# The first cross-attention of a two-layer Perceiver block, in pairs of steps, with the rotation's halves exchanged by DMA

**Trace summary.** How to read it: one execution, slowest core, us unless ns; L and a number is a source line. 1 busy time by engine, 2 the same in 40 slices (tenths; PEclk the granted TensorE clock), 3 DMA queues, 4 the chain that set the end, 5 groups by cost and what they waited for, 6 DMA issues and landing times. The chain is left out here.

```text
span 803.9 us, 12141 instructions; the slowest of 8 cores (780.1 to 803.9 us)
## 1 busy us (share of the span) xinstructions
PE 768.8 (96%) x4398; PEld 613.9 (76%) x4398; DVE 555.0 (69%) x1097; ACT 409.4 (51%) x721; POOL 227.8 (28%) x238
## 2 busy tenths in 40 slices
PE   7998999999999999999999999999989989978897
PEld 6576888888888888888888888887766456656844
DVE  5668778869968988986997996776566533313432
ACT  3456556665756676675577664765312422310231
POOL 2543234234324334432433432432023100000000
PEclk9887888889999999999999999999999999989999
DMA  8310010020001001001002002000059996992910
GB/s 253 104 53 1 1 53 7 2 60 7 1 19 42 8 8 52 8 8 54 8 1 61 7 1 60 2 8 7 8 125 305 314 313 213 311 311 75 316 58 4
DMA packets 56203, 65.29 MB, mean 81 GB/s; under 512 B 14968, under 2 KB 48200, under 8 KB 56016
## 3 DMA queue, kind: packets, MB, share of 16 engines
q1 hardware_dynamic: 56144, 64.52, 26.8%
HBM read 64.38 MB, written 0.13 MB: 80 GB/s over the span
## 5 line engine op out<-in xcount | busy, mean ns | idle before, releaser
L454 POOL TENSOR_TENSOR keys<-kcos,ksin 128x512 f32<-128x512 f32 x128 | 167.7, 1311 | 320.3 <-DVE ksin L618 320.3
L525 ACT ACTIVATE p_hi<-clipped 128x512 fp32r<-128x512 f32 x128 | 81.1, 633 | 182.6 <-DVE clipped L627 182.6
L821 PEld LDWEIGHTS ps<-qblk,keys 128*128 128x128 f32 x1024 | 138.7, 199 | 14.8 <-DVE p_lo L635 1.9
L821 PE MATMUL ps<-qblk,keys 128*128 128x128 f32 x1024 | 141.7, 284 | 1.2 <-POOL keys L454 1.2
L627 DVE TENSOR_SCALAR clipped<-ps 128x512 f32<-128x512 f32 x128 | 87.8, 686 | 61.7 <-PE ps L821 60.9
L213 PE MATMUL ps<-zT_hi,wk_hi 128*128 128x512 f32 x256 | 115.7, 452 | 1.1 <-DVE zT_lo L651 0.7
L213 PE MATMUL ps<-p_hi,z_hi 128*128 128x512 f32 x256 | 105.0, 410 | 3.4 <-DVE p_lo L635 2.4
L214 PE MATMUL ps<-p_lo,z_hi 128*128 128x512 f32 x256 | 103.8, 405 | 0.0
L215 PE MATMUL ps<-p_hi,z_lo 128*128 128x512 f32 x256 | 103.8, 405 | 0.0
L215 PE MATMUL ps<-zT_hi,wk_lo 128*128 128x512 f32 x256 | 103.4, 404 | 0.0
L214 PE MATMUL ps<-zT_lo,wk_hi 128*128 128x512 f32 x256 | 103.3, 404 | 0.0
(11 more groups left out here) (334 smaller groups left out, 968.2 us busy)
## 6 DMA issues: line engine op xcount, KB each, us to landing
room<-in_ctx SPq DMA_DIRECT2D x11, 1024.0 KB, 7.1
x_rawT<-in_ctx_T SPq DMA_DIRECT2D x8, 1024.0 KB, 11.4
up_a<-in_L_ffn_w SPq DMA_DIRECT2D x8, 512.0 KB, 10.7
down_a<-in_L_ffn_w SPq DMA_DIRECT2D x8, 512.0 KB, 11.8
x_raw<-in_ctx SPq DMA_DIRECT2D x4, 1024.0 KB, 12.9
up_a<-in_L_ffn_W SPq DMA_DIRECT2D x3, 1024.0 KB, 14.6
down_a<-in_L_ffn_W SPq DMA_DIRECT2D x3, 1024.0 KB, 13.8
up_c<-in_L_ffn_W SPq DMA_DIRECT2D x3, 1024.0 KB, 15.6
```

Source lines behind the costliest of these rows:

```text
L454: nc.gpsimd.tensor_tensor(out=keys[u % 2][:, t % HALF, (t // HALF) * HS:(t // HALF + 1) * HS], in0=kcos[t % 2][:], in1=ksin[t % 2][:], op= ...
L525: nc.scalar.activation(p_hi[n % NH][:], clipped[n % 2][:], ACT.Exp, scale=DH ** -0.5)
L821: last = nc.tensor.matmul(score_ps[t % 2][:, j * P:(j + 1) * P], keys[u % 2][:, j, t * P:(t + 1) * P], qblk[u % 2][:, j].rearrange("p a n ...
```

**Old kernel.**

| | us |
|---|---|
| median of 3 runs (lowest, highest) | 807.56 (806.3, 886.48) |
| the profiled execution | 805.6 |
| its span on the slowest core, core 1 | 803.9 |
| spans of the eight cores | 798.0, 803.9, 782.2, 785.5, 784.7, 780.1, 789.8, 784.6 |
| granted TensorE clock of the eight cores | 0.955, 0.957, 0.989, 0.991, 0.992, 0.992, 0.983, 0.994 |

**Computes.**

```python
b, n, _ = latents.shape
lat = layer_norm(latents, ln_lat_g, ln_lat_b)
ctx = layer_norm(context, ln_ctx_g, ln_ctx_b)
q = (lat @ Wq).reshape(b, n, HEADS, DHEAD).transpose(0, 2, 1, 3)
k, v = jnp.split(ctx @ Wkv, 2, axis=-1)          # both then split into heads
k = apply_rope(k, cos, sin)                      # [x1*cos - x2*sin, x2*cos + x1*sin]
attn = jnp.einsum('bhnd,bhsd->bhns', q, k) * DHEAD ** (-0.5)
attn = jax.nn.softmax(jnp.clip(attn, -11.0, 11.0), axis=-1)
out = jnp.einsum('bhns,bhsd->bhnd', attn, v).transpose(0, 2, 1, 3).reshape(b, n, INNER)
return out @ Wo + bo
```

**Change tried.** TensorE takes the work by pairs of steps: two score groups (now two steps ahead), the turning of a context part, two key projections (now twelve steps ahead), two weightings. ScalarE no longer swaps halves: VectorE multiplies the projected key in PSUM by a sine table whose sign sits on the other half, and two DMAs move the halves of the product across into `ksin_moved`. GpSimd takes over the split of `p_lo`, which now reads `clipped` in SBUF, where the second exponential is written in place; the score bank in PSUM comes free with the clip. The context is normed by ScalarE, with a shift made by VectorE. The context is loaded in halves, and the steps of the denominators are spread over the unit. The order of the small jobs (`TURN_AT`, `NORM_AT`, values, output) moves with it.

```diff
+    NC = 3
     ksin = [sb(f"ksin{i}", [P, HS], own) for i in range(2)]
-    kcos = [sb(f"kcos{i}", [P, HS], own) for i in range(2)]
+    ksin_moved = [sb(f"ksin_moved{i}", [P, HS], own) for i in range(2)]
+    kcos = [sb(f"kcos{i}", [P, HS], own) for i in range(NC)]
-    AHEAD = 2
+    FIRST = 10
+    AHEAD = 4
...
+    def keys_in(n):
+        if n < 0:
+            return ()
+        return range(*(min(FIRST + 2 * i, i + ST + AHEAD, UNITS * ST) for i in (n, n + 1)))
...
# SyncE
+            def move_halves(m):
+                sp.wait_ge(key_read, m + 1)
+                if m >= 2:
+                    sp.wait_ge(key_ready, m - 1)
+                for i in range(2):
+                    to, of = slice(64 * i, 64 * i + 64), slice(64 - 64 * i, 128 - 64 * i)
+                    sp.dma_start(ksin_moved[m % 2][to], ksin[m % 2][of]).then_inc(key_moved[m % 2], 16)
...
# GpSimd
+            def split(n):
+                pool.wait_ge(exp_done, n + 1)
+                if n >= NH:
+                    pool.wait_ge(mix_mm, n - NH + 1)
+                nc.gpsimd.tensor_tensor(out=p_lo[n % NH][:], in0=clipped[n % 2][:], in1=p_hi[n % NH][:].bitcast(F32),
+                                        op=ALU.subtract).then_inc(p_split, 1)
...
             for u in range(UNITS):
+                for t in range(0, ST, 2):
+                    n = u * ST + t
+                    for m in (*keys_in(n - 2), *keys_in(n - 1)):
+                        add_key(m)
+                    for i in (n + 2, n + 3):
+                        if i < UNITS * ST:
+                            split(i)
+                    if t == 2 and 0 < u < UNITS - 1:
                         queries(u + 1)
...
# ScalarE
-                nc.scalar.copy(ksin[t % 2][0:64], keys_ps[t % 2][64:128])
-                nc.scalar.copy(ksin[t % 2][64:128], keys_ps[t % 2][0:64]).then_inc(key_swapped, 1)
...
-                nc.scalar.activation(score_ps[t % 2], clipped[n % 2][:], ACT.Exp, scale=DH ** -0.5).then_inc(exp_done, 1)
+                nc.scalar.activation(clipped[n % 2][:], clipped[n % 2][:], ACT.Exp, scale=DH ** -0.5).then_inc(exp_done, 1)
...
+            def context_norm(b, tiles):
+                act.wait_ge(shift_ready, b + 1)
+                for t in range(ST)[tiles]:
+                    last = nc.scalar.activation(raw[:, t, :], raw[:, t, :], ACT.Identity, bias=ctx_shift[:, t:t + 1],
+                                                scale=ctx_work.rstd[:, t:t + 1])
...
# VectorE
+                nc.vector.scalar_tensor_tensor(out=ksin[m % 2][:], in0=keys_ps[t % 2], scalar=kbias[:, pair:pair + 1], in1=sinT[:, at],
+                                               op0=ALU.add, op1=ALU.mult)
+                if m >= NC:
+                    dve.wait_ge(key_ready, m - NC + 1)
+                nc.vector.scalar_tensor_tensor(out=kcos[m % NC][:], in0=keys_ps[t % 2], scalar=kbias[:, pair:pair + 1], in1=cosT[:, at],
                                                op0=ALU.add, op1=ALU.mult).then_inc(key_read, 1)
...
-                nc.vector.tensor_tensor(out=p_lo[n % NH][:], in0=score_ps[t % 2], in1=p_hi[n % NH][:].bitcast(F32),
-                                        op=ALU.subtract).then_inc(p_split, 1)
...
# TensorE
+            score(0)
+            score(1)
             for u in range(UNITS):
+                for t in range(0, ST, 2):
                     n = u * ST + t
+                    for i in (n + 2, n + 3):
+                        if i < UNITS * ST:
+                            score(i)
+                    if turn_group(u, t):
+                        turn_context(*turn_group(u, t))
+                    for m in (*keys_in(n), *keys_in(n + 1)):
+                        project_key(m)
+                    weigh(u, t)
+                    weigh(u, t + 1)
```

More of the change, by code:

```diff
@@ L314, in cross_attention_0 @@
     ctx_work = NormWork(sb, sem, "ctx", own, ST)
+    ctx_shift = sb("ctx_shift", [P, ST], own)
+    shift_ready = sem("shift_ready")
     keys_ps = [ps[:, 0, :], ps[:, 1, :]]
@@ L327, in cross_attention_0 @@
     wq_loaded = sem("wq_loaded"); wk_loaded = sem("wk_loaded"); wvo_loaded = sem("wvo_loaded")
-    rope_loaded = sem("rope_loaded"); ctx_loaded = sem("ctx_loaded"); first_loaded = [sem(f"first_loaded{i}") for i in range(2)]
+    rope_loaded = sem("rope_loaded"); ctx_loaded = [sem(f"ctx_loaded{i}") for i in range(2)]
     consts_made = sem("consts_made")
@@ L334, in cross_attention_0 @@
     z_normed = sem("z_normed"); z_rounded = sem("z_rounded"); z_split = sem("z_split"); z_turned = sem("z_turned"); zT_ready = sem("zT_ready")
-    key_mm = sem("key_mm"); key_swapped = sem("key_swapped"); key_read = sem("key_read"); key_sin = sem("key_sin"); key_ready = sem("key_ready")
+    key_mm = sem("key_mm"); key_moved = [sem(f"key_moved{i}") for i in range(2)]; key_read = sem("key_read"); key_ready = sem("key_ready")
     score_mm = sem("score_mm"); clip_done = sem("clip_done"); exp_done = sem("exp_done"); p_split = sem("p_split")
@@ L385, in _, with store_denominators, gather_denominators, store_reciprocals @@
             sp.dma_start(c.sa_wgate[:], A["L0_attn_Wgate"].rearrange("(k p) n -> p k n", p=P)).then_inc(c.sa_loaded, 16)
-            def spread_denominators(u):
-                sp.wait_ge(mix_copied, KT * (u + 1))
+            def move_halves(m):
[5 more added lines that the diff above has]
+                    sp.dma_start(ksin_moved[m % 2][to], ksin[m % 2][of]).then_inc(key_moved[m % 2], 16)
+            def store_denominators(u):
+                sp.wait_ge(mix_copied, KT * u + 1)
+                sp.dma_start(den_rows[u:u + 1], mix[0:1, 0, 8 * (u % 2):8 * (u % 2) + 8, (u // 2) % 2, :]).then_inc(den_stored, 16)
+            def gather_denominators(u):
+                sp.wait_ge(den_stored, 16 * (u + 1))
+                sp.dma_start(den_few[:], den_rows[u].rearrange("h n -> (h n)").rearrange("(p m) -> p m", p=P)).then_inc(den_gathered, 16)
+            def store_reciprocals(u):
+                sp.wait_ge(few_ready, u + 1)
+                sp.dma_start(rden_rows[u].rearrange("h n -> (h n)").rearrange("(p m) -> p m", p=P), rden_few[:]).then_inc(rden_stored, 16)
+            def spread_reciprocals(u):
+                sp.wait_ge(rden_stored, 16 * (u + 1))
                 if u >= 4:
@@ L402, in spread_denominators @@
                                  heads[:, a].to_broadcast([64, HALF, N])).then_inc(den_spread, 16)
[L404 to L419, removed]
+            def load_context(b, hf):
+                sp.wait_ge(z_split, 2 * b - 1 + hf)
+                sp.wait_ge(z_turned, 2 * KT * (b - 1) + KT * (hf + 1))
+                sp.dma_start(raw[:, halves(hf)], ctx_d[b][:, halves(hf)]).then_inc(ctx_loaded[hf], 16)
@@ new lines, in _ @@
+            for part, i in START:
+                if part == "key":
+                    move_halves(i)
+                if part == "stats":
+                    load_context(1, i)
+            for u in range(UNITS):
+                for t in range(ST):
+                    for m in keys_in(u * ST + t):
+                        move_halves(m)
+                    if u % 2 == 0 and t in (6, 7) and u // 2 + 2 < B:
+                        load_context(u // 2 + 2, t - 6)
+                    if u > 0 and t == 2:
+                        store_denominators(u - 1)
+                    if u > 0 and t == 3:
+                        gather_denominators(u - 1)
+                    if u > 0 and t == 6:
+                        store_reciprocals(u - 1)
+                    if u > 0 and t == 7:
+                        spread_reciprocals(u - 1)
+                if u == UNITS - 2:
+                    sp.wait_ge(z_split, 2 * B)
+                    sp.wait_ge(z_turned, 2 * KT * B)
+                    sp.dma_start(c.pick, A["pick"]).then_inc(c.sa_loaded, 16)
+                    sp.dma_start(c.sa_wqk, A["L0_attn_Wqk"].rearrange("(k p) n -> p k n", p=P)).then_inc(c.sa_loaded, 16)
+                    sp.dma_start(c.sa_wproj, A["L0_attn_Wproj"].rearrange("(k p) n -> p k n", p=P)).then_inc(c.sa_loaded, 16)
@@ L443, in queries @@
                     pool.wait_ge(score_mm, (u - 1) * ST)
+                else:
+                    pool.wait_ge(q_act, HALF * (u + 1))
                 shape = [P, HALF, 2, N]
@@ L446, in queries, with add_key @@
                                         in1=pair_mask[:].unsqueeze(1).unsqueeze(3).to_broadcast(shape), op=ALU.mult).then_inc(qblk_ready, 1)
-            def add_key(u, t):
-                n = u * ST + t
-                pool.wait_ge(key_sin, n + 1)
+            def add_key(m):
+                u, t = divmod(m, ST)
+                pool.wait_ge(key_moved[m % 2], 32 * (m // 2 + 1))
                 if t % HALF == 0 and u >= 2:
@@ L454, in add_key @@
                 nc.gpsimd.tensor_tensor(out=keys[u % 2][:, t % HALF, (t // HALF) * HS:(t // HALF + 1) * HS],
-                                        in0=kcos[t % 2][:], in1=ksin[t % 2][:], op=ALU.add).then_inc(key_ready, 1)
```

(192 more changed lines are left out.)

39 lines of the change are left out of this document (7 added, 32 removed).

**Outcome.** The edit cost 5.6% of the run time.

| | before | after |
|---|---|---|
| median, us | 806.93 (805.85 to 886.48, 4 runs) | 857.6 (848.62 to 880.48, 4 runs) |
| ratio | | 1.056 (95%: 1.0464 to 1.0656) |
| profiled execution, us | 805.6 | 848.62 |
| its span on the slowest core, us | 803.9 (core 1) | 846.9 (core 0) |
| granted clock of the eight cores | 0.955 to 0.994 | 0.910 to 0.945 |

A forecast was written before the change was run, and what follows sets the result against it. TensorE was taken to bound the first cross-attention. From 805.6 us, 2 (order), 2.8 and 1.5 (idle time) came off, giving about 799; some idle time returning made it 801 us, 8 times in 10 between 786 and 812.

The forecast's parts named there:

- TensorE bounds the stretch and its products don't change: First cross-attention, 180 to 500 us: TensorE busy 319.42 of 320 us on core 1; its products keep number and shape.
- pairs save almost nothing, 0.03 us each: Score groups in pairs: 1.79 us a pair against 1.82 for two single groups, 2 us in all over 64 pairs.
- idle time of 2.8 us, where the first weightings wait for their splits, and of 1 to 2 us more would go: Idle time goes: 2.8 us between 60 and 70 us, 1 to 2 us at the stage's last keys and start.
- the second operation fits on GpSimd, at about 1.31 us: Two steps cost GpSimd 5.2 us, 6.5 to 8 where queries or roots fall, against 7.3 on TensorE; little to spare.
- the exchange by DMA fits in its lead of four steps: The exchange by DMA has a lead of four steps and should fit; no time was added for it.
- VectorE and ScalarE, which the change relieves, set nothing in the stretch: First cross-attention, 180 to 500 us: both engines had room; beyond 2 us from the order, only idle time can go.
- The strongest way to the other side: GpSimd, or VectorE waiting ahead of key products, stretches each of 64 pairs 0.4 us: 26 us more, about 830 us.
- the low clock comes again as before, and no more: The reduced clock core 1 shows up to 180 us was expected again; without it the time would be near 785.

**Why the prediction was wrong.**

The main cause of the slowdown is where the change put the context loads and the statistics. The loads went behind the exchanges of keys in SyncE's queue, at steps 6 and 7 of a unit, and VectorE's statistics into step 0 of the next, ahead of that pair's key products. On core 4 VectorE so came to a context's statistics 1.3 us after the second half of the load was issued; in the kernel before they ran 10.7 us after it (95 and 105 us). VectorE waited 43.5 us for loads on the slowest core, and TensorE 26.7 us for key products; in the kernel before the two waits were 0.2 and 0.4 us. With nothing changed but earlier loads, the kernel took 803.65 us, where the changed kernel took 857.6 and the kernel before 806.93 to 808.07.

- **That TensorE bounds the stretch and its products don't change: right.** With the loads earlier TensorE is busy for 320.00 of 320 us at full clock.
- **That pairs save almost nothing, 0.03 us each: right in kind.** A pair takes 7.29 us, two single steps took 2 x 3.67 = 7.34: 0.05 us, some 3 us over 64 pairs.
- **That idle time of 2.8 us, where the first weightings wait for their splits, and of 1 to 2 us more would go: not borne out.** With the loads earlier TensorE is idle for 6.5 us between 50 and 90 us on core 4, where it was idle for 3.5: waits for keys (2.6 us) and key products (3.9 us) came in place of the waits for splits. On cores without a long stretch of reduced clock the median span was 784.0 us in that kernel's profiled execution and 784.7 before, so the forecast gain of 5 us isn't there either, though 803.65 us lies close to the forecast 801.
- **That the second operation fits on GpSimd, at about 1.31 us: right.** It took 1.32 us, and with the loads earlier GpSimd is busy 227 of 320 us.
- **That the exchange by DMA fits in its lead of four steps: right for the exchange, wrong for what shares its queue.** With the loads earlier, TensorE's waits for keys and key products are 2.8 and 3.8 us in all on its slowest core, at the start, and none in the units. But SyncE issues in order, and the context load behind the exchanges was late. The prediction priced the exchange's own landing and left out the waits that it puts ahead of other transfers.
- **That VectorE and ScalarE, which the change relieves, set nothing in the stretch, so that only idle time could go: this is the step that failed.** VectorE is 54% busy after the change, and still it sets TensorE's pace at eight or nine places, because one wait in its program holds up everything behind it: idle time of an engine that isn't the bottleneck did cost time here. The Trainium skill, "PSUM — Partial Sum Buffer", section "Engine vs sequencer instructions", says that the queues of ScalarE, VectorE and GpSimd are strict first in, first out. The trace agrees: key products whose keys were done at about 469 us ran at 477.6, behind statistics that waited until 475.5. With the statistics behind the key products, and the loads of the units as late as ever, TensorE's waits fell from 24 to 4 us and the time from 834.2 to 811.7 us (on another chip, where the kernel before took the same 808 us).
- **The strongest way to the other side named the right engine and the wrong measure.** It was "a wait of VectorE ahead of the key products", priced at 0.4 us in each of 64 pairs, 26 us in all, and 830 us. The wait was 2 to 7 us, once for most contexts and at the start, and not the same in each pair. Against the kernel with all loads moved earlier, the one with only the loads of the start moved lost 30 us, and the one with only those of the units moved some 7 us. The two do not add up to the 48 us that moving both gave back; the rest stays open.
- **That the low clock comes again as before, and no more: half right.** The first stretch at 0.81, up to 184 us, came again, on six cores where it had been on two. But in the profiled run cores 0 and 1 had a second one, and cores 6 and 7 a single late one, from 272 to 431 us. On core 0 the second lasted from about 212 to 374 us: six passes of a key projection take 1.58 us in it (302.14 to 303.72 us) and 1.39 us at full clock (307.51 to 308.90 us, with the loads earlier), so 162 us of it cost, by estimate, 162 x (1 - 1.39/1.58) = 19 us. TensorE's waits for key products and splits grew by 24 us, from 2.8 to 26.7. The two make up the 43 us between the two slowest cores (846.9 and 803.9 us), but so close a fit is partly luck, as what the order saves and the short falls of the clock behind gaps are left out.

**What to carry to other kernels.**

Before an operation that waits for a load is moved forward on an engine, look for what stands behind it in that engine's program: an engine that is half idle still stops a busy one if a bank or a buffer is freed only behind the wait. When transfers that wait for compute join a queue, everything issued behind them inherits those waits, so put the loads with the longest way ahead of them, or the work that waits for a load behind the work that frees buffers. Both cures were a few moved lines here, and the large part of the change (order, exchange, split) was worth 0.6% at most.

**What the runs showed of the hardware.**

The granted clock has a value beside full speed and the lower level of 1.2 GHz: 0.81, in long stretches of about 160 us, on both cores of a pair at once or nearly so. On core 0 after the change it is 0.81 in every half microsecond from 220 to 235 us, and products of 512 columns start 0.26 us apart, against 0.23 at full clock. In the kernel before cores 0 and 1 had one from about 24 to 183 us, the six others had none; TensorE was as busy at its end as in its middle. The rows are core 0 after the change, around its second such stretch:

```profile
200.00:210.00 10.00, 5.72 (x19) 4.60 (x20) 8.70 (x23) 1.15 (x2) 2.78 (x3) 0.66 0.27 63
210.00:220.00 10.00, 10.00 (x50) 8.69 (x49) 5.50 (x9) 5.05 (x9) 9.10 (x8) 0.85 0.31 69
220.00:240.00 20.00, 20.00 (x119) 17.36 (x119) 10.21 (x15) 9.57 (x17) 10.21 (x9) 0.81 0.28 64
340.00:360.00 20.00, 18.61 (x87) 16.00 (x87) 11.94 (x31) 5.68 (x10) 8.74 (x8) 0.81 0.45 112
360.00:380.00 20.00, 20.00 (x117) 17.27 (x117) 10.84 (x17) 10.89 (x20) 16.41 (x14) 0.87 0.35 80
```

A gap of 6.2 us, 4.3 of it in the first row, and a fall to the lower level (0.50, from 201 to 207 us) stand ahead of it; then the clock was full for some 4 us. Such later stretches (after 100 us) showed in the profiled runs of two kernels, the changed one and the one with only the loads of the start earlier, on four and on two cores; both had gaps in the units. But most gaps had only a short fall behind them, and the kernel before with early statistics had gaps and none of these stretches in its profiled run. With the late loads kept and the gaps gone (statistics behind the key products) the profiled run had no later stretch. Whether a gap sets one off stays open.
